# Reordering both ends and the middle passage of a graph-network kernel

### Which function is being tuned?

```python
def reference(x, src, dst, edge_attr_48, W1, b1, W2, b2, W3, b3):
    # x: (100000, 128) f32; edge_attr_48: (50000, 48) f32; dst: (50000,), sorted
    # W1: (176, 256), W2: (256, 256), W3: (256, 128), all f32
    agg_edge = jax.ops.segment_sum(edge_attr_48, dst, num_segments=100000)
    h = silu(concatenate([x, agg_edge], axis=1) @ W1 + b1)
    h = silu(h @ W2 + b2)
    y = x + (x + h @ W3 + b3)
    m = mean(y, axis=-1, keepdims=True)
    v = var(y, axis=-1, keepdims=True)
    return (y - m) / sqrt(v + 1e-5)
```

### What does the change do?

The targets are converted in halves by ScalarE and VectorE, and TensorE waits for each half by itself. GpSimd clears two buffers later in its setup. In the passage from edges to nodes ScalarE and VectorE split x of the first two groups ahead of storing the last two chunks' sums (and of choosing their rows); layer 1 of the first group issues its six products with x for both halves before the waits for the stored sums and the table rows, and its four products with the table rows after them; the 8 filler matmuls before the node phase are replaced by 4 behind the first layer 1. In the loop the wait for the table rows moves behind the first three products of layer 1, and the norm chain has 16 operations in place of 18. In the drain the last layer 3 and the last transposes write banks of their own, GpSimd scales the rows of the held group and part of the second last, VectorE reads the last group's rows from PSUM, and the stores follow the new order.

```diff
@@ -375,18 +386,27 @@
                         .then_inc(out_stored[s.slot(-LAG, OUT_RING)], 16)
 
             node_steps(sp, step)
-            sp.wait_ge(norm_done, held + 1)
+            sp.wait_ge(last_by_pool, 1)
             sp.dma_start(out[(groups - 1 - held) * GROUP:(groups - held) * GROUP, :]
                          .rearrange("(p j) c -> p (j c)", j=NODES_J),
                          out_rows[0:NODES_P, held % OUT_RING, :, :].rearrange("p j c -> p (j c)"))\
                 .then_inc(out_stored[held % OUT_RING], 16)
-            for k, (done, count) in enumerate(((last_by_act, 1), (last_by_pool, 1), (last_by_act, 2), (last_by_pool, 2),
-                                               (last_by_act, 3), (last_by_act, 4), (last_by_act, 5), (last_by_dve, 1))):
-                sp.wait_ge(done, count)
+
+            def store_last(k):
                 rows = out[(RING - 1 - k) * GROUP:(RING - k) * GROUP, :].rearrange("(p j) c -> p (j c)", j=NODES_J)
                 for part in (slice(0, FILL_PARTS), slice(FILL_PARTS, NODES_P)):
                     sp.dma_start(rows[part, :], y_rows[part, k, :, :].rearrange("p j c -> p (j c)"))\
                         .then_inc(last_stored, 16)
+
+            for k, (done, count) in enumerate(((last_by_act, 1), (last_by_pool, 2), (last_by_act, 2), (last_by_pool, 3),
+                                               (last_by_act, 3), (last_by_act, 4))):
+                sp.wait_ge(done, count)
+                store_last(k)
+            sp.wait_ge(last_by_dve, 1)
+            sp.wait_ge(last_by_pool, 4)
+            store_last(RING - 2)
+            sp.wait_ge(last_by_dve, 2)
+            store_last(RING - 1)
             for r in range(OUT_RING):
                 sp.wait_ge(out_stored[r], 16 * (last // OUT_RING))
             sp.wait_ge(last_stored, 2 * 16 * RING)
@@ -413,8 +433,6 @@
             nc.gpsimd.tensor_scalar(first_over[:], first_bits[:].bitcast(F32), 2.5, None, ALU.mult).then_inc(firsts_made, 1)
             nc.gpsimd.memset(zeros[:, 0:zero_cols], 0.0).then_inc(zeros_made, 1)
             nc.gpsimd.memset(below[:], -1.0).then_inc(pool_setup, 1)
-            nc.gpsimd.memset(agg_in[:], 0.0).then_inc(agg_cleared, 1)
-            nc.gpsimd.memset(aggT[:].bitcast(F32), 1.0).then_inc(ones_made, 1)
 
             nc.gpsimd.iota(spare[:], [[EDGE_TILE, CHUNK]], base=nodes, channel_multiplier=1,
                            allow_small_or_imprecise_dtypes=True).then_inc(consts_made, 1)
@@ -433,6 +451,8 @@
 
 
 
+            nc.gpsimd.memset(agg_in[:], 0.0).then_inc(agg_cleared, 1)
+            nc.gpsimd.memset(aggT[:].bitcast(F32), 1.0).then_inc(ones_made, 1)
             pool.wait_ge(dve_setup, ROWS_DONE)
@@ -510,13 +530,22 @@
                 landed(chunks, u, IN_FLIGHT)
                 pool.sem_inc(tiles_landed, 1)
 
-            pool.wait_ge(norm_chain, (last // NORM_BATCH + 1) * 18)
-            for g in (1, 3):
-                for j in range(NODES_J):
-                    k = g * NODES_J + j
-                    ins = nc.gpsimd.tensor_scalar(y_rows[:, g, j, :], y_rows[:, g, j, :], mean[:, 0, k:k + 1],
-                                                  rstd[:, 0, k:k + 1], ALU.subtract, ALU.mult)
+            def scale_rows(to, g, js=range(NODES_J)):
+                for j in js:
+                    q, k = divmod(g % RING * NODES_J + j, n_stat)
+                    ins = nc.gpsimd.tensor_scalar(to[:, j, :], y_rows[:, g % RING, j, :], mean[:, q, k:k + 1],
+                                                  rstd[:, q, k:k + 1], ALU.subtract, ALU.mult)
                 ins.then_inc(last_by_pool, 1)
+
+            pool.wait_ge(norm_chain, (held // NORM_BATCH + 1) * NORM_OPS)
+            pool.wait_ge(out_stored[held % OUT_RING], 16 * (held // OUT_RING))
+            scale_rows(out_rows[0:NODES_P, held % OUT_RING, :, :], held)
+            pool.wait_ge(norm_chain, (last // NORM_BATCH + 1) * NORM_OPS)
+            for g in (last + 1, last + 3):
+                scale_rows(y_rows[:, g % RING, :, :], g)
+            pool.wait_ge(chain_b, NORM_OPS)
+            pool.wait_ge(y_rows_ready, groups - 1)
+            scale_rows(y_rows[:, RING - 2, :, :], groups - 2, js=LAST_POOL)
 
@@ -544,8 +573,8 @@
             def keep_awake(times):
 
                 for _ in range(times):
-                    nc.tensor.matmul(bank[6][0:EDGE_TILE, 0:CHUNK // 2 * EDGE_TILE], select[:, 1, :],
-                                     target_parts[:, 0:CHUNK // 2 * EDGE_TILE], start=True, stop=True)
+                    nc.tensor.matmul(bank[7][:, 0:GROUP], w1x_hi[:, 0:128],
+                                     w2_hi[:].rearrange("p t n -> p (t n)")[:, 0:GROUP], start=True, stop=True)
 
             def sum_chunk(c, b):
 
@@ -560,9 +589,12 @@
                                             start=True, stop=True)
                 last.then_inc(summed, 1)
 
-            pe.wait_ge(parts_ready, 1)
             for c in range(2):
                 for n in range(2):
+                    if c == 0:
+                        pe.wait_ge(parts_ready, n + 1)
+                    if c == 0 and n == 1:
+                        pe.wait_ge(top_rounded, 1)
                     spread_half(c, c, n)
             for c in range(2 + PART_CHUNKS):
                 spread_next(c, c % 2)
@@ -597,17 +629,30 @@
             sum_chunk(chunks - 2, 0)
             sum_chunk(chunks - 1, 1)
             pe.wait_ge(dve_setup, NEEDS_READY)
-            keep_awake(8)
 
             pe.wait_ge(weights_split, 10)
-            pe.wait_ge(sums_stored, chunks)
-
-            def layer_3(s):
+
+            def layer_1_nodes(s, m):
+                d = s.off % 2
+                cols = slice(m * 128, (m + 1) * 128)
+                o = l1_ps[m][:, 0:GROUP]
+                nc.tensor.matmul(o, w1x_hi[:, cols], x_hi[:, d, :], start=True, stop=False)
+                nc.tensor.matmul(o, w1x_hi[:, cols], x_lo[:, d, :], start=False, stop=False)
+                nc.tensor.matmul(o, w1x_lo[:, cols], x_hi[:, d, :], start=False, stop=False)
+
+            def layer_1_edges(s, m):
+                d = s.off % 2
+                cols = slice(m * 128, (m + 1) * 128)
+                o = l1_ps[m][:, 0:GROUP]
+                nc.tensor.matmul(o, w1e_hi[:, cols], aggT[:, d, :], start=False, stop=False)
+                nc.tensor.matmul(o, w1e_lo[:, cols], aggT[:, d, :], start=False, stop=True).then_inc(l1_done, 1)
+
+            def layer_3(s, at=None):
                 if s.has(-2):
 
                     d = s.off % 2
-                    o = l3_ps[:, 0:GROUP]
-                    if s.has(-3):
+                    o = (l3_ps if at is None else at)[:, 0:GROUP]
+                    if at is None and s.has(-3):
                         pe.wait_ge(yT_ready, s.done(-3))
                     for t in range(HALVES):
...
             def step(s):
                 if s.has(0):
 
-                    d = s.off % 2
+                    first = not s.in_loop and s.group(0) == 0
                     pe.wait_ge(x_lo_ready, s.done(0))
-                    pe.wait_ge(aggT_ready, s.done(0))
-                    if not s.in_loop and s.group(0) == 0:
-                        pe.wait_ge(ones_made, 1)
                     if s.has(-1):
                         pe.wait_ge(h1_ready, s.done(-1))
-                    for m in range(HALVES):
-                        cols = slice(m * 128, (m + 1) * 128)
-                        o = l1_ps[m][:, 0:GROUP]
-                        nc.tensor.matmul(o, w1x_hi[:, cols], x_hi[:, d, :], start=True, stop=False)
-                        nc.tensor.matmul(o, w1x_hi[:, cols], x_lo[:, d, :], start=False, stop=False)
-                        nc.tensor.matmul(o, w1x_lo[:, cols], x_hi[:, d, :], start=False, stop=False)
-                        nc.tensor.matmul(o, w1e_hi[:, cols], aggT[:, d, :], start=False, stop=False)
-                        nc.tensor.matmul(o, w1e_lo[:, cols], aggT[:, d, :], start=False, stop=True)\
-                            .then_inc(l1_done, 1)
+                    if first:
+
+                        for m in range(HALVES):
+                            layer_1_nodes(s, m)
+                        pe.wait_ge(ones_made, 1)
+                        pe.wait_ge(sums_stored, chunks)
+                        pe.wait_ge(aggT_ready, 1)
+                        for m in range(HALVES):
+                            layer_1_edges(s, m)
+                        keep_awake(AWAKE)
+                    else:
+                        for m in range(HALVES):
+                            layer_1_nodes(s, m)
+                            if m == 0:
+                                pe.wait_ge(aggT_ready, s.done(0))
+                            layer_1_edges(s, m)
                 if s.has(1) and s.slot(1, 2) == 0:
 
                     for k in (1, 2):
@@ -680,11 +729,13 @@
 
             node_steps(pe, step)
             layer_2(drain[0])
+            turn_y(drain[0])
             layer_3(drain[0])
-            turn_y(drain[0])
```

(169 more changed lines are left out.)

31 lines of the change are left out of this document (18 added, 13 removed).

### What does the profiler show before the change?

One profiled execution on the slowest core, in us unless ns is written; L12 is line 12 of the kernel. 1 busy time (PEld: TensorE's weight loads), 2 busy tenths in 40 slices (PEclk: granted clock), 3 DMA queues, 4 the chain that ended last, 5 costly groups with the idle time before them and its releaser, 6 DMA issues.

```text
span 1552.6 us, 34297 instructions
## 1 busy us (share of the span) xinstructions
PE 1528.1 (98%) x7772; PEld 1298.9 (84%) x7772; DVE 1400.5 (90%) x3688; ACT 1336.1 (86%) x2164; POOL 947.8 (61%) x561
## 2 busy tenths in 40 slices
PE   8998999999999999999999999999999999999995
PEld 8997888888888888888888888888888888888884
DVE  6665899999999999999999999999999999999996
ACT  3336899999999999999999999999999999999996
POOL 5347887888878877888877877787887500000001
PEclk9999999999999999999999999999999999999997
DMA  9954355455455555455555555454554533333322
GB/s 306 342 168 79 43 95 98 99 94 99 91 101 92 97 93 100 92 98 97 95 97 93 98 94 98 94 95 95 101 94 96 92 91 87 86 87 85 90 72 79
DMA packets 339212, 163.16 MB, mean 105 GB/s; under 512 B 273410, under 2 KB 306400, under 8 KB 339180
## 3 DMA queue, kind: packets, MB, share of 16 engines
q1 hardware_dynamic: 172780, 152.28, 36.2%
q0 software_dynamic: 166400, 10.51, 13.2%
HBM read 81.66 MB, written 80.19 MB: 104 GB/s over the span
## 4 chain that ended last, share of the span: by engine, by line
PE 97%; DVE 1%; ACT 1%; issue 0%; DMA 0%; ACTq 0%; SPq 0%; DVEq 0%
PE bank L630 11%; PE bank L631 11%; PE bank L632 11%; PE l_both L660 6%; PE l_both L663 6%; PE bank L614 6%; PE l_both L664 6%; PE l_both L661 6%; PE bank L615 6%; PE l_both L662 6%; PE bank L616 6%; PE bank L643 6%; PE bank L559 5%; PE bank L673 3%; PE l_both L535 1%; PE bank L535 1%
## 5 line engine op out<-in xcount | busy, mean ns | idle before, releaser
L499 POOL DMA_INDIRECT node_sums<-sums_out,rows_out x400 | 858.1, 2145 | 228.1 <-issue 223.1
L630 PE MATMUL bank<-h_hi,w_hi 128*128 128x500 f32 x800 | 311.2, 389 | 0.0
L631 PE MATMUL bank<-h_lo,w_hi 128*128 128x500 f32 x800 | 311.2, 389 | 0.0
L632 PE MATMUL bank<-h_hi,w_lo 128*128 128x500 f32 x800 | 310.6, 388 | 0.0
L745 ACT ACTIVATE h<-bank,b_col 128x500 f32<-128x500 f32 x400 | 270.0, 675 | 41.1 <-PE bank L632 36.3
L1002 DVE TENSOR_TENSOR h_lo<-h,h_hi 128x500 fp32r<-128x500 f32 x400 | 265.1, 682 | 37.5 <-ACT h_hi L750 35.2
L1077 DVE TENSOR_TENSOR h_lo<-h,h_hi 128x1000 fp32r<-128x1000 f32 x200 | 241.9, 1210 | 24.5 <-ACT h_hi L789 19.8
L750 ACT ACTIVATE h_hi<-h 128x500 fp32r<-128x500 f32 x400 | 249.2, 623 | 16.2
L774 ACT ACTIVATE h<-l_both 128x1000 f32<-128x1000 f32 x200 | 201.8, 1009 | 61.5 <-PE l_both L664 54.6
L789 ACT ACTIVATE h_hi<-h 128x1000 fp32r<-128x1000 f32 x200 | 207.2, 1036 | 2.5
L1045 DVE TENSOR_SCALAR out_rows<-y_rows,mean,rstd 125x128 f32<-125x128 f32 x573 | 195.8, 403 | 0.0
(11 more groups left out here) (118 smaller groups left out, 2928.0 us busy)
## 6 DMA issues: line engine op xcount, KB each, us to landing
x_in<-xT SPq DMA_DIRECT2D x200, 250.0 KB, 4.7
out<-out_rows SPq DMA_DIRECT2D x192, 250.0 KB
node_sums<-out_rows SPq DMA_DIRECT2D x30, 625.0 KB, 8.1
agg_in<-node_sums SPq DMA_DIRECT2D x200, 93.8 KB
edges<-edge_rows SPq DMA_DIRECT2D x50, 196.0 KB, 5.9
node_sums<-sums_out,rows_out POOLq DMA_INDIRECT x400, 5.1
out<-y_rows SPq DMA_DIRECT2D x8, 240.0 KB
yT<-target_rows SPq DMA_DIRECT2D x2, 195.3 KB
```

Of the source, the lines that this page charges most:

```text
L499: nc.gpsimd.indirect_dma_start(table, bass.IndirectOffsetOnAxis(ap=rows_out[:, b, u:u + 1], axis=0), sums_out[:, b, u, :], None, bounds_ch ...
L630: nc.tensor.matmul(o, w2_hi[:, t, cols], h1_hi[:, d, t, :], start=(t == 0), stop=False)
L631: nc.tensor.matmul(o, w2_hi[:, t, cols], h1_lo[:, d, t, :], start=False, stop=False)
L632: last = nc.tensor.matmul(o, w2_lo[:, t, cols], h1_hi[:, d, t, :], start=False, stop=(t == HALVES - 1))
```

### How long did it take before?

| | |
|---|---|
| time, median of 3 runs | 1554.3 us (1553.41 to 1554.54) |
| time of the profiled execution | 1554.44 us |
| its span | 1552.6 us |
| TensorE matmul busy | 1528.1 us (98%) |
| TensorE weight load busy | 1298.9 us (84%) |
| VectorE busy | 1400.5 us (90%) |
| ScalarE busy | 1336.1 us (86%) |
| GpSimd busy | 947.8 us (61%) |
| mean granted TensorE clock | 0.992 of full speed |
| share of TensorE in the chain that ended last | 97% |

### Faster or slower?

Run time went down by 0.95%.

The changed kernel takes 1539.49 us (median, 1538.73 to 1539.69), against 1554.3 us before: a ratio of 0.9905 with a 95% interval of 0.9888 to 0.9922, so 14.8 us less. The prediction was 1549.1 us with a range of 1546.4 to 1551.8. The profiled execution has a span of 1537.9 us against 1552.6 us, 14.7 us less, and its parts can be read by laying the two traces side by side at the same piece of work.

A forecast was written before the change was run, and what follows sets the result against it. The prediction held TensorE never short of work between passage and drain, so only the ends count: 1554.3 - 1.5 (start and passage) - 3.7 (drain) = 1549.1 us, range 1546.4 to 1551.8.

The forecast's parts named there:

- the drain's sum: Drain: own bank, scaling off VectorE, shorter norm chain and direct PSUM reads, with 16 stores coming close together, give -3.7 us.
- Start and passage: From the target conversions to the first groups' layer 1: counted together at -1.5 us.
- The step that failed: Passage: first groups' table rows and second group's x follow the scatter, which starts at 96.69 us and does not move.
- the passage swallows most of the 1.8: Passage: most of the about 1.8 us gained by the earlier first product is lost again there.
- the last sums are held until near 128 us: Passage: ScalarE first splits the second group's x, there about 126.5 us at the earliest; first layer 1 ends about 1 us later.
- the 8 filler products ahead of the node phase: Passage: the sum counts nothing for dropping them; only the strongest way to be slower names the dropped fillers.
- the slow products of group 1: Passage: fillers behind layer 1 should end the stretch of products 0.42 us apart, not 0.23.
- The start: Start: with conversions in halves on two engines, the first product can begin about 1.8 us earlier, shifting the edge phase equally.
- the shorter norm chain and the moved wait in the loop give nothing: Loop: TensorE is never short of work between passage and drain, so both changes gain nothing.
- The strongest way to be slower: Held last sums and dropped fillers slow TensorE, costing 4 us; stores eat most of the drain's gain: 1555.5 us; slower 0.03.
- The last addition of x: Drain: at 1537.24 us before, it comes about 2.5 us earlier.

### Why was the prediction wrong, and where it was right?

The time came out at 1539.5 us, and the forecast was 1549.1. The direction was right, and the drain's sum was right to 0.1 us, in part by luck. Start and passage were forecast at 1.5 us together and gave 8.0 us, and the loop was forecast at nothing and gave 3.0 us.

- **The main cause of the 14.8 us is the passage from the edges to the nodes, with 5.9 us by the two traces** (the silu of group 1 starts 8.03 us earlier, of which the start made 2.17). With the passage alone put back in the old order, the kernel took 1544.5 us, 5.0 us more. By the two timelines the 5.9 us are 1.9 us of the 8 filler products that stood ahead of the transposes, 1.2 us of layer 1 of group 0, which starts on an x that was split early while the last sums are stored, 1.3 us of group 1, whose table rows are no longer split behind the silu of group 0 and whose products with x no longer wait for them, and 1.5 us of the clock (the products of layer 1 of group 1 were 0.42 us apart, at the lower level of 1.2 GHz with a granted clock of 0.66 from 132 to 137 us, and are 0.23 us apart, at 2.4 GHz, now). Runs bear on parts of this: in the changed kernel with the fillers put back they cost 1.9 us up to the end of layer 1 of group 1, and with x split late again 1.8 us; in the kernel before, with only the wait for the table rows moved behind the first three products, the clock stayed up and the passage was 2.3 us shorter.
- **The step that failed: "the table rows of the first groups, and x of the second, issued at 123.80, follow the scatter", from which it was concluded that "the passage swallows most of the 1.8" that the start gains, and that the last sums are held until near 128 us.** The load at 123.80 us is x of group 3, the fourth load of x. Those for groups 0 and 1 stand ahead of it, at 103.01 to 110.41 us. So x was there when ScalarE wanted to split it ahead of the last sums (118.86 us in the changed kernel), these were stored at 121.89 us, 2.17 us earlier than before, and nothing swallowed the start. With the start alone changed the kernel took 1550.7 us beside 1553.6, and the silu of group 0 started at 128.16 us, not at 130.28.
- **A term was put at nothing without a reason: the 8 filler products ahead of the node phase.** The sum counts nothing for their going. They took 2.05 us, and they were on the path for 1.9 us. The prediction expected the slow products of group 1 to end, and they did, but not through the 4 fillers put behind layer 1, as it said: without these the kernel took 1539.2 us and kept its clock.
- **The start: the first product was forecast 1.8 us earlier and came 1.45 us earlier**, as the warm-up products then stood in its way. That the edge phase ended 2.17 us earlier is due to the clock for the other 0.7 us: it was at 0.79 of full speed from 7 to 12 us after a rest of 1.84 us and is at 1.00 now.
- **The step "the shorter norm chain and the moved wait in the loop give nothing" failed, by 3.0 us.** The matmul busy share was 99.97% from 350 to 450 us in the kernel before, which hid that a dozen groups started layer 1 late by up to 0.45 us. The largest of them in the timeline of the kernel before: VectorE is done with the table rows (L1071) at 1030.63 us, and layer 1 (L660), which waits for them, starts 0.10 us behind:

```profile
1029.75 0.17 DVE L974 SCALAR_TENSOR_TENSOR shift<-mean,rstd 125x16 f32<-125x16 f32 x1
...
1029.95 0.68 DVE L1071 TENSOR_TENSOR aggT<-bank,aggT 48x500 fp32r<-48x500 f32 x1
...
1030.73 0.47 PE L660 MATMUL l_both<-x_hi,w1x_hi 128*128 128x500 f32 x1 [0.20 <-issue]
```

  All the larger ones are in the steps in which the norm chain ends (its last row, L974, is the first of the three). Two operations of 0.17 us less in the chain took them away: with the moved wait put back and the short chain kept, the kernel took 1538.9 us and lost nothing; with the wait moved alone and the chain left long, the loop got only 0.8 us of the 3.0 back, as VectorE was then late for layer 3.
- The Trainium skill, in "Perfetto Trace Analysis", section "Identifying the Most-Contended Engine", holds that the busy share of matmuls is no good measure of TensorE's headroom and that the busy share of the weight loads is better. This case agrees: from 350 to 450 us the matmul share goes from 99.97% to 100.00%, which shows almost nothing, and the weight loads go from 84.12% to 84.28%, a ratio of 1.0019, beside the 3.0 us of 1361.1 (0.22%) that the loop gained.
- **The strongest way to be slower, that the held last sums and the dropped fillers let TensorE rest and run slow for longer, did not come.** No sum was held. Without the 4 fillers behind layer 1 TensorE rested 1.19 us and kept its clock, and the kernel took 1539.2 us.
- **The drain: forecast -3.7 us, measured -3.66 us** from the last silu of layer 1 to the end of the span (28.83 to 25.17 us). The sum is right and its terms are not, so this is partly luck. The forecast gave all of it to the new order and the shorter chain. But with the drain's code as before and only a wait in the loop moved, the drain took 27.75 us, 1.1 us less, because the last products of layer 3 kept the clock at its high level. That leaves 2.6 us for the changes themselves. The last addition of x, forecast 2.5 us earlier, comes 2.1 us earlier (13.47 to 11.35 us behind the last silu), of which the clock alone gave 0.7 us (12.80 us in that kernel). ScalarE has two groups of 1.6 us left to scale, as forecast. No run put one of the drain's changes back, so how the 2.6 us split among them stays open.
- **What was right of the failed step**: the scatter does follow the clearing of the table, and it does gate the passage, only for groups 2 and 3. In the kernel before there was room for it. In the changed kernel the transposes of these groups start at 128.58 us without a wait, 4.43 us after the load of the table rows of group 3 was issued; where they did wait, they started 3.5 to 4.2 us after it, so little room is left. With the scatter delayed by 4.0 us alone, the kernel took 1541.9 us, 2.4 us more, and the transposes waited 3.43 us.

### What carries over to other kernels?

When a load is said to gate something, count the loads from the first one of the program, and not from the edge of the stretch that is looked at: the timeline of the loading queue alone, from its first load on, shows which group each belongs to. A pipeline whose slowest engine looks 100% busy can still lose time to another engine that is late by tenths in one step of four; compare the periods of its rings (56.00 us against 56.43 us here, for 8 groups), and shorten the late engine's work, since moving a wait only moved the lateness to the next one. When the granted clock of a stretch differs before and after a change, price the clock by itself: it was 1.5 of the passage's 5.9 us and 1.1 of the drain's 3.7 us here, and a forecast that leaves it out can still come out right by chance. After a reorder has paid, ask what it has come up against: here the next limit is clearing the table by DMA ahead of the first scatter.

### What did the runs show of the hardware?

- Rests of the same length did not always bring TensorE's clock down. In the passage of the changed kernel with the old order put back, rests of 1.42, 1.18 and 0.31 us were followed by products 0.42 us apart (granted clock 0.66 from 130 to 135 us); in the kernel before with only the wait moved, rests of 1.42, 1.19 and 0.31 us in the same places were not (1.00 from 130 to 140 us). In the drain a rest of 2.20 us was followed by products 0.42 us apart in the kernel before, and by products 0.23 us apart, in the same code, in the kernel with the wait moved. The clock fell in the passage behind a rest of 2.92 us with the fillers put back ahead, and stayed up behind a longer one of 3.43 us with the scatter delayed. What a rest costs here can't be read from its length alone.
- How late the scatter starts varied between batches of runs: from 20 to 60 us the kernel before moved 341 GB/s and the changed one 332, and four kernels that were measured together on one chip moved 311 to 321, and the scatter's first copy came at 101.55 us or later there, at 97.78 us or earlier in the others with the table clearing unchanged. No kernel has a trace on two chips, so it is not shown that the chip is the cause. The kernels with the old passage have room for a late scatter (their transposes of groups 2 and 3 came at 132.87 us or later, without waiting for table rows), and those with a new one do not.
- In the kernel before the last group of the loop that started layer 1 late did so at 1171.16 us, and GpSimd's scatter ends in the stretch from 1150 to 1250 us (its busy share is 63.64% there and 0 from 1250 us on). The Trainium skill, in "SBUF — State Buffer", section "SBUF: two separate sides", tells of a pair of SBUF ports that GpSimd's operations and some of VectorE's hold in turn for a whole instruction. The times would fit it, but no run here took GpSimd away alone, so whether the scatter is what makes VectorE late stays open.
